# Two groups of four heads packed into one chunk of 128 rows ahead of the output projection

**Trace summary.** How to read it: one execution, slowest core, us unless ns; L and a number is a source line. 1 busy time by engine, 2 the same in 40 slices (tenths; PEclk the granted TensorE clock), 3 DMA queues, 4 the chain that set the end, 5 groups by cost and what they waited for, 6 DMA issues and landing times.

```text
span 682.4 us, 11178 instructions
## 1 busy us (share of the span) xinstructions
PE 621.8 (91%) x4003; PEld 506.3 (74%) x4003; DVE 388.1 (57%) x777; ACT 301.2 (44%) x446; POOL 143.5 (21%) x147
## 2 busy tenths in 40 slices
PE   4988788899899999999999897889998999999995
PEld 3767666677788888888887565646665878888884
DVE  6478432895334444444457699794448652344455
ACT  3566363436423333333332484328745453333331
POOL 5511024232302222222230000000223132222220
PEclk9999897999989999999999899899999999999999
DMA  8455477200001111111110024402320000111101
GB/s 323 114 220 195 112 184 189 70 24 24 23 2 47 46 46 46 46 46 46 46 47 0 1 65 154 135 1 86 95 87 32 1 23 26 50 43 46 48 22 61
DMA packets 27204, 49.00 MB, mean 72 GB/s; under 512 B 4672, under 2 KB 9184, under 8 KB 27168
## 3 DMA queue, kind: packets, MB, share of 16 engines
q1 hardware_dynamic: 26848, 48.38, 22.6%
q10 hardware_dynamic: 320, 0.13, 0.1%
HBM read 36.57 MB, written 11.93 MB: 71 GB/s over the span
## 4 chain that ended last, share of the span: by engine, by line
PE 66%; DVE 19%; ACT 4%; issue 4%; DMA 3%; SPq 2%; POOL 1%; DVEq 0%; ACTq 0%; POOLq 0%
PE PS L534 31%; PE PS L938 16%; DVE nmx L1480 4%; PE PS L837 3%; PE PS L822 2%; PE PS L795 2%; PE PS L678 2%; PE PS L680 2%; DMA qk_slot<-k_scr 2%; DVE x L1545 2%; PE PS L691 1%; PE PS L578 1%; SPq L368 1%; DVE stats L1379 1%; DMA w_raw<-in_wqkv 1%
## 5 line engine op out<-in xcount | busy, mean ns | idle before, releaser
L1222 ACT ACTIVATE qk_hi<-xn 128x512 fp32r<-128x512 f32 x82 | 51.7, 631 | 171.0 <-DVE xn L1687 139.6
L534 PE MATMUL PS<-h_hi,wqkv_hi 128*128 128x512 f32 x304 | 103.8, 399 | 2.3 <-DVE h_lo L1413 1.6
L534 PE MATMUL PS<-h_hi,wqkv_lo 128*128 128x512 f32 x272 | 92.8, 396 | 2.6 <-DVE xn L1597 2.6
L1684 DVE TENSOR_TENSOR pr<-pr,PS 128x512 f32<-128x512 f32 x60 | 41.2, 687 | 88.3 <-PE PS L534 79.8
L1691 DVE TENSOR_TENSOR qk_lo<-xn,qk_hi 128x512 fp32r<-128x512 f32 x70 | 48.4, 692 | 47.8 <-ACT qk_hi L1222 47.8
L1218 ACT ACTIVATE pr<-PS 128x512 f32<-128x512 f32 x82 | 48.8, 595 | 52.5 <-PE PS L534 52.5
L534 PEld LDWEIGHTS PS<-h_hi,wqkv_hi 128*128 128x128 f32 x304 | 57.9, 190 | 14.5 <-DVE h_lo L1413 1.8
L534 PE MATMUL PS<-h_lo,wqkv_hi 128*128 128x512 f32 x160 | 63.6, 397 | 0.0
L534 PEld LDWEIGHTS PS<-h_hi,wqkv_lo 128*128 128x128 f32 x272 | 51.1, 188 | 14.9 <-DVE xn L1597 4.3
L1480 DVE TENSOR_REDUCE nmx<-PS 128x512 f32 (+4 forms) x96 | 54.3, 638 | 4.5 <-PE PS L696 4.2
L938 PE MATMUL PS<-wqkv_hi,qk_hi 128*128 128x256 f32 x288 | 53.5, 285 | 0.9 <-POOL qk_lo L506 0.8
(11 more groups left out here) (254 smaller groups left out, 1396.2 us busy)
## 6 DMA issues: line engine op xcount, KB each, us to landing
fw_raw<-in_ffn SPq DMA_DIRECT2D x41, 384.0 KB, 3.0
qk_slot<-q_scr SPq DMA_DIRECT2D x64, 132.0 KB
qk_slot<-k_scr SPq DMA_DIRECT2D x64, 64.0 KB
q_scr<-qk_hi SPq DMA_DIRECT2D x12, 256.0 KB
q_scr<-qk_lo SPq DMA_DIRECT2D x12, 256.0 KB
wmod<-in_wmod SPq DMA_DIRECT2D x1, 1536.0 KB, 13.4
x<-in_x SPq DMA_DIRECT2D x2, 512.0 KB, 3.9
wmod<-in_wmod SPq DMA_DIRECT2D x1, 1024.0 KB, 9.7
```

What stands on the lines that cost most here:

```text
L534: ins = nc.tensor.matmul(dst, left(a, c), right(b, c), start=n == 0, stop=n == total - 1)
L1222: nc.scalar.activation(hidR[b][0], hid[b], ACT.Copy).then_inc(f["hi"], 1)
L1684: tt(hid[buf] if half is None else gu[buf], gact[buf], PS[:, 5, :], ALU.mult).then_inc(f["gu"], 1)
```

**Starting point.**

| what | value |
|---|---|
| median of 3 runs | 683.5 us |
| profiled execution, its own time | 684.2 us |
| its span, first to last instruction | 682.4 us |
| TensorE busy | 621.8 us, 91% |
| VectorE busy | 388.1 us, 57% |
| ScalarE, GpSimd busy | 301.2 us, 143.5 us |
| line 837, output projection, on the chain that ended last | 3% of the span |
| granted TensorE clock, whole span | 0.979 |
| the same, 110 to 114 us (TensorE busy 1.66 of 4.00) | 0.67 |
| the same, 114 to 116 us and 116 to 123 us | 0.50 and 0.84 |
| line 1499, multiplication by the inverse sum, 16 times | 424 / 425 / 1867 ns least, median, most |

**Computes.**

```python
B, S, EMBED_DIM, NUM_HEADS, HEAD_DIM = 2, 512, 256, 16, 16
...
probs = jax.nn.softmax(scores, axis=-1)
out = jnp.einsum('bhnij,bhnjd->bhnid', probs, vc)
...
# out (B, S, 256), its column h * 16 + d is head h; then
y = out @ w_out.T
x = x + gate * y
```

**Change tried.** Group g now writes its normalised outputs, still transposed, into half g % 2 of the 32 columns of each block of a second buffer, oP. An even group ends there. An odd group transposes oP back, so that 128 rows hold 16 rows of the even group and 16 of the odd one in each strip, and makes the high and low parts once for both. The output matrix is arranged in the same order of rows, without padding: two chunks per batch. GpSimd makes a low part at odd groups only, and TensorE's waits count chunks.

```diff
-OC = H * VW // P
+OC = H * DH // P
...
+CHUNKS = B * OC
...
-            def out_low(l, g):
-
-                pool.wait_ge(at[l]["oh"], g + 1)
-                b, c = g // BQ, g % BQ
-                nc.gpsimd.tensor_tensor(oT[b][1][:, c, :], oN, oT[b][0][:, c, :].bitcast(F32), ALU.subtract)\
+            def out_low(l, c):
+
+                pool.wait_ge(at[l]["oh"], c + 1)
+                b, k = c // OC, c % OC
+                nc.gpsimd.tensor_tensor(oT[b][1][:, k, :], oN, oT[b][0][:, k, :].bitcast(F32), ALU.subtract)\
                     .then_inc(at[l]["ol"], 1)
...
-                    out_low(l, g)
+                    if g % 2:
+                        out_low(l, g // 2)
                     if g in (2, 3, QUADS - 2):
                         i = min(g - 2, 2)
                         weights_low(l, i, i % 2)
...
-                        pe.wait_ge(at[l]["ol"], BQ)
+                        pe.wait_ge(at[l]["ol"], OC)
                         project_out(l, 0, range(OC), True, (range(NT), (0, 1))[l])
...
                 zero(Y1_BANK, Y1_BANK + 1)
-                pe.wait_ge(at[l]["ol"], QUADS - 1)
+                pe.wait_ge(at[l]["ol"], CHUNKS - 1)
                 project_out(l, 1, range(OC - 1), False)
-                pe.wait_ge(at[l]["ol"], QUADS)
+                pe.wait_ge(at[l]["ol"], CHUNKS)
                 project_out(l, 1, range(OC - 1, OC), False)
...
             def outputs(l, g):
                 a = at[l]
                 blocks = oF.rearrange("p (j c) -> p j c", c=VW)
+                ge(a["on"], g)
                 dve.wait_ge(a["o"], g + 1)
...
-                tt(blocks[:, :, 0:DH], blocks[:, :, 0:DH], rden[:, :].unsqueeze(2).to_broadcast([P, NT * VW // 8, DH]),
+                half, c = g % 2, g // 2
+                packed = oP.rearrange("p (j c) -> p j c", c=VW)[:, :, half * DH:(half + 1) * DH]
+                tt(packed, blocks[:, :, 0:DH], rden[:, :].unsqueeze(2).to_broadcast([P, NT * VW // 8, DH]),
                    ALU.mult).then_inc(a["on"], 1)
+                if half == 0:
+                    return
                 dve.wait_ge(a["on"], g + 1)
-                ge(a["ol"], g)
-                nc.vector.transpose(oN, oF).then_inc(a["od"], 1)
-                dve.wait_ge(a["od"], g + 1)
+                ge(a["ol"], c)
+                nc.vector.transpose(oN, oP).then_inc(a["od"], 1)
+                dve.wait_ge(a["od"], c + 1)
                 if l:
                     nc.vector.memset(oN[:, 0:1], 0.0).then_inc(a["oz"], 1)
-                    dve.wait_ge(a["oz"], g + 1)
-                nc.vector.tensor_copy(oT[g // BQ][0][:, g % BQ, :], oN).then_inc(a["oh"], 1)
+                    dve.wait_ge(a["oz"], c + 1)
+                nc.vector.tensor_copy(oT[c // OC][0][:, c % OC, :], oN).then_inc(a["oh"], 1)
...
 def by_output_rows(w):
 
-    w = np.pad(w.T.reshape(H, DH, D), ((0, 0), (0, VW - DH), (0, 0)))
+    w = w.T.reshape(OC, 2, SLOTS, DH, D).transpose(0, 2, 1, 3, 4)
     return np.ascontiguousarray(w.reshape(OC, P, D))
```

More of the change, by code:

```diff
@@ L158, in build @@
         o_parts = sb("o_parts", [P, 3, S])
-        oF, oN = o_parts[:, 0, :], o_parts[:, 2, :]
+        oF, oP, oN = (o_parts[:, i, :] for i in range(3))
         scb = oN.rearrange("p (n q) -> p n q", q=P)
```

**Outcome.** The edit saved 1.5% of the run time.

The changed kernel takes 674.34 us (median of 4 runs, 670.15 to 678.17) against 683.77 us before (4 runs); the ratio is 0.9849, interval 0.9802 to 0.9896. So it is faster by 1.5%, about 9 to 10 us. Its profiled execution took 673.89 us, with a span of 672.1 us and a granted clock of 0.984.

A forecast was written before the change was run, and what follows sets the result against it. Two engines were taken to bind in turn, TensorE with its projection matmuls, then VectorE. Layer 0's 5.9 and layer 1's 4.3 us made 10.2 saved, less about 1.5 for waits: 675.0 us, range 671.0 to 680.0.

The forecast's parts named there:

- Layer 0, the first projection halved, 2.8 us for VectorE: Layer 0, first projection: halving its matmuls frees 3.3 us, of which VectorE, with its own gated add first, takes about 2.8.
- Group 4 sheds its second transpose and cast, 1.15: Layer 0, group 4: dropping the second transpose and cast saves 0.72 + 0.43 us, 1.15.
- Layer 0, last group, 2.0 us from matmuls hidden behind VectorE: End of layer 0: chunk 0 is done while VectorE works, so 6.7 us become about 4.7, 2.0 saved.
- Layer 1, two blocks halved, 2.9: Layer 1: two blocks of 24 projection matmuls, 2.86 us each, halve and save 2 x 1.43 = 2.9 us.
- The last multiplication runs free, 1.4: Layer 1, final multiplication: 1.87 us beside GpSimd's weight splitting against a median of 0.43; GpSimd splits sooner, saving 1.4.
- 1.5 us lost to waits on loaded queries and keys: Deduction from both layers' savings: TensorE, arriving sooner, may wait for loaded queries, keys and ScalarE, costing about 1.5 us.
- The way to the other side that was named: Before each last chunk TensorE idles longer, the clock falls to 0.50 and loads swallow the rest; then about 685 us.

**Why the prediction was right in its total and wrong in some of its steps.**

The forecast was 675.0 us, range 671 to 680; the kernel took 674.34 us against 683.77 before, ratio 0.9849 (0.9802 to 0.9896).

**Main cause.** Two savings on one path: half of the projection matmuls of the first batch, and VectorE's and GpSimd's work of the even groups. With VectorE's and GpSimd's lighter work alone (all 192 matmuls kept, by repeating chunks) the kernel took 679.95 us, 3.8 us less than before (ratio 0.9944, interval 0.9908 to 0.9980). With the halved matmuls alone, and VectorE and GpSimd doing all their old work, it took 683.58, no gain clear of the noise (0.9998, 0.9964 to 1.0032). With both it gains 1.5%, more than the two apart. The halved matmuls alone gained 2.9 us around layer 0's first projection, and lost half of it before that attention ended, more later: TensorE stood idle 2.34 and 2.94 us for VectorE and GpSimd (2.79 and 0.96 in the kernel before), and the granted clock fell to 0.50, that is to 1.2 GHz, while the last group's values ran (2.46 us against 1.40) and behind the last release. Filling the two gaps with matmuls of zeros bears this out: 680.5 us, ratio 0.9953 (0.9922 to 0.9985), clock 1.00 at both places, 1.70 us less in the two stretches; the intervals with and without filling overlap a little, so it is the trace more than the time that shows it. In the changed kernel the gaps are 1.2 and 2.6 us, the clock stayed at 1.00 in its trace, and filling them brought no gain to be seen (674.01 us). It is not the length of the second gap that saves it: with the last weight split moved, the same gap of 2.63 us was followed by 0.50.

The two parts measured apart, with the clock held in layer 0, give 0.47% + 0.56%, some 7 us of the 10; given their intervals the rest may be noise. The halved matmuls with the gaps filled still took 1.8 us more than the kernel before from layer 1's projection to the end (153.20 against 151.44). Some 0.6 us of it lies behind layer 1's gap, which was not filled there: it was 4.2 us long, and the clock fell to 0.50 behind it, where the changed kernel's gap was 2.8 us and its clock 1.00. The other 1.2 us lie in the last 8 us of the kernel, behind a gap of 1.97 us that every kernel here has; the clock was 0.54 there, and 0.50 with the halved matmuls unfilled, but 1.00 in the six other traces. Why it fell in these two is open.

Step by step:

- *Layer 0, the first projection halved, 2.8 us for VectorE.* Right: from the start of group 3's first transpose to that of group 4's 16.21 us became 13.58, so 2.6.
- *Group 4 sheds its second transpose and cast, 1.15.* Right, and a little small: from group 4 to group 7 15.51 became 13.96, so 1.55; the add to x that took 1.14 us beside GpSimd's low part takes 0.69 now that group 4 has none.
- *Layer 0, last group, 2.0 us from matmuls hidden behind VectorE.* The mechanism was right, the size off: 1.28. The low part took 1.64 us, not 1.3 (VectorE subtracts beside it; it had taken 1.66 in the kernel before too), and the six matmuls 0.98, not 0.7. The gain comes from TensorE's earlier start, as the first chunk no longer waits for group 6: the stretch fell to 6.22 us with the lighter VectorE and GpSimd and all matmuls kept, and stayed at 7.75 with the matmuls halved alone (7.45 before).
- *Layer 1, two blocks halved, 2.9.* Right: 2.86 to 1.44 us each.
- *The last multiplication runs free, 1.4.* This step failed. It did fall from 1.87 to 0.42 us, but GpSimd's split of weights, which had slowed it, only moved to an earlier place, beside the normalisation, which rose from 2.35 to 3.85 us and is on the path too: 1.44 gained at the last group and 1.29 given back before it. Moving the splits alone in the kernel before did the same (3.85 and 0.42 us), with no gain to be seen in the time (686.29 us, ratio 1.0019, 0.9980 to 1.0058). Moving the changed kernel's last split behind everything gave the normalisation back (2.35), and the time was the same within the noise, 674.97 us; in its trace the gated adds of the second batch came 0.6 to 0.7 us later behind the last group in both layers, where the clock had fallen (0.86 and 0.56 in the windows around them).
- *1.5 us lost to waits on loaded queries and keys.* This failed as well, with the opposite sign: such a wait went away. In layer 1 a load of weights stands ahead of queries in SyncE's queue and waits for a split; before, that split came at 491.63 us and TensorE stood 0.94 us for the queries. GpSimd now splits a group earlier, the wait is gone, and the stretch ahead of the first add is shorter by 2.48 us, of which the halved block explains 1.43. The split moved alone brought 1.00 of it. The loss that was feared does show where the split is not moved: with the matmuls halved alone TensorE waited 1.4 us for the queries. In layer 0 the longest wait for keys was 3.67 us in the changed kernel's trace against 2.74, but 2.82 with its gaps filled and 2.89 with the last split moved, so no loss there is shown.

So the touched stretches came to 9.52 us, where 10.2 less 1.5 had been forecast. That the total came out so near is in part luck: the two steps that failed, 1.3 too much and about 2.5 too little, and the smaller misses partly cancel.

The way to the other side that was named was TensorE idle longer before each last chunk and the clock down to 0.50. In the changed kernel the idle time did grow, in layer 0 from 0.96 to 2.63 us, but its clock stayed at 1.00. With the halved matmuls alone both came true, and that is part of what took away their gain.

**What to carry to other kernels.**

Taking work off an engine that then waits for another turns the work into a gap, and the gap can cost clock on top: price the gap, and look at the granted clock behind it, before adding up matmuls. Removing matmuls and shortening the engine they wait for belong in one change; each alone brought about 0 and 3.8 us here, both together 9 to 10. When GpSimd's work moves, ask beside which VectorE instruction it lands, and which load in the queue waits for it.

**What the runs showed of the hardware.**

- With the halved matmuls alone the clock fell from 1.00 to 0.50 behind gaps of TensorE of 2.34 and 2.94 us, and matmuls of 0.28 us became 0.41. Behind gaps of 1.2 and 2.6 us in the changed kernel it did not, nor behind 2.79 in the kernel before; there a gap of 1.53 us ahead of a block at 186.56 us was followed by 0.53. Gaps of 2.63 and 2.76 us left it at 1.00 in the changed kernel, and with its last weight split moved gaps of the same lengths at the same places were followed by 0.50 and 0.56. So the length of one gap did not decide it alone.
- VectorE instructions beside GpSimd's split of weights (1.84 us) were held up by 1.1 to 1.5 us: a multiplication of two SBUF tensors took 1.87 or 1.57 us in place of 0.43, the four scalings of the normalisation 3.85 in place of 2.35. By the Trainium skill, "SBUF — State Buffer", section "Who interferes with whom", a VectorE instruction with two SBUF inputs contends with a GpSimd instruction that reads SBUF; the rows of the multiplication agree.
- Executions of one program scatter by some 10 us (679.18 to 689.65 in 31 runs of the kernel before). Part lies early: two programs alike up to there reached the first group's transpose at 90.24 and 95.51 us. Differences of 1 us are read from stretches of the trace, not from the median.
